# Queries projected feature-major, keys and values made ahead of the attention steps and fetched from DRAM

## What was changed

The transfers are issued by SyncE (`sp`). The queries are projected with features on the partitions (weights are the stationary factor, 256 token columns move), the first halves of the four heads in one block and the second halves in another, so that the rotation works on whole blocks. Eight transfers from SBUF to SBUF then put the halves of each head where the scores want them. The keys (as feature rows) and values of all heads and sequences are made and rotated before the first step, written to DRAM, and fetched for each step two steps ahead. The projection runs two steps ahead instead of one. The scores of the two pairs of heads have PSUM banks of their own until the routing starts. The loop over the middle steps is unrolled. The core of the diff:

```diff
+            def load_keys(n, g, b, c):
+                if n < B:
+                    sp.wait_ge(key_out[2 * b], 32)
+                    sp.wait_ge(key_out[2 * b + 1], 32)
+                    sp.wait_ge(val_out[b], 16)
+                else:
+                    sp.wait_ge(pv_ps, 2 * (n - B) + 2)
+                for h in range(2):
+                    sp.dma_start(kT[h * HD:(h + 1) * HD, c, :], k_all[b, g].rearrange("a e s -> (a e) s"))\
+                      .then_inc(kT_in[c], 16)
+                sp.dma_start(v_sb[:, c, :, :], v_all[b, :, :, g * HD:(g + 1) * HD].rearrange("t p n -> p t n"))\
+                  .then_inc(v_in[c], 16)
+
+            def queries(n, g, b, c):
+                sp.wait_ge(rope_add, n + 1)
+                if n >= 2:
+                    sp.wait_ge(score_ps, 2 * (n - 2) + 2)
+                for h in range(GH):
+                    for a in range(2):
+                        r = (h % 2) * HD + a * HALF
+                        sp.dma_start(qT[r:r + HALF, n % 2, h // 2, :], rot[h * HALF:(h + 1) * HALF, a, :])\
+                          .then_inc(qT_in[n % 2], 16)
...
+            RAW_STEPS = {3: 2, 7: 3, 11: 4, 14: 5, 17: 6, 20: 7}
+            SLOT_STEPS = (4, 5, 6, 8, 9, 10, 12, 13, 15, 16)
+            for n in range(STEPS):
...
+                if n + 2 < STEPS:
+                    load_keys(*at(n + 2))
+                    queries(*at(n + 2))
+                if n in RAW_STEPS:
+                    load_raw(RAW_STEPS[n])
+                if n in SLOT_STEPS:
+                    load_slot(RAW_SLOT + 1 + SLOT_STEPS.index(n))
...
+            def keys(j):
+                b, w = j // 2, j % 2
+                pe.wait_ge(kv_split, 1)
+                pe.wait_ge(hl_set, b + 1)
+                wait(pe, key_mul, j - 2)
+                f = slice(w * P, (w + 1) * P)
+                for a in range(2):
+                    for k in range(KD):
+                        mm = three(psum[:, KEY_BANK[j % 3], a * S:(a + 1) * S], k_hi[:, k, a, f], k_lo[:, k, a, f],
+                                   hT[:, b, 0, k, :], hT[:, b, 1, k, :], k == 0, k == KD - 1)
+                mm.then_inc(key_ps, 1)
+
+            def all_values(b):
+                pe.wait_ge(kv_split, 2)
+                wait(pe, val_set, 2 * b)
+                for t in range(2):
+                    tok = slice(t * P, (t + 1) * P)
+                    for k in range(KD):
+                        mm = three(psum[:, VAL_BANK + t, :], hT[:, b, 0, k, tok], hT[:, b, 1, k, tok],
+                                   v_hi[:, k, :], v_lo[:, k, :], k == 0, k == KD - 1)
+                    mm.then_inc(val_ps, 1)
...
-            def proj(i, g, b, c, t):
...
-                for k in range(KD):
-                    mm = three(psum[:, PJ + t, 0:QKV], hT[:, b, 0, k, tok], hT[:, b, 1, k, tok],
-                               *proj_weights(g, k), k == 0, k == KD - 1)
+            def proj(i, g, b, c):
+                pe.wait_ge(attw_split, g + 1)
+                if is_step(i, 0):
+                    pe.wait_ge(rope_T_set, 1)
+                wait(pe, rope_mul, i)
+                wait(pe, x1_set, i - 4)
+                for a in range(2):
+                    for k in range(KD):
+                        mm = three(psum[:, PJ, a * S:(a + 1) * S], *proj_weights(g, k, a),
+                                   hT[:, b, 0, k, :], hT[:, b, 1, k, :], k == 0, k == KD - 1)
                 mm.then_inc(proj_ps, 1)
-
-            def qkT(i, g, b, c):
...
             def scores(i, g, b, c, p):
                 m = 2 * i + p
-                pe.wait_ge(qT_set, i + 1)
-                pe.wait_ge(kT_set, i + 1)
-                wait(pe, exp_set, m)
+                if p == 0:
+                    pe.wait_ge(qT_in[i % 2], 16 * 2 * GH * (i // 2 + 1))
+                    pe.wait_ge(kT_in[c], 32 * (i // B + 1))
+                wait(pe, exp_set, m if routed(i) else m - 1)
...
             def output(i, g, b, c):
...
+                pe.wait_ge(rope_mul, min(i + 5, STEPS))
...
             def step(*now):
...
                 scores(*now, 0)
...
-                if more:
-                    proj(*after(*now), 0)
-                    proj(*after(*now), 1)
+                if not is_step(n, STEPS - 2) and not is_step(n, STEPS - 1):
+                    proj(*after(*after(*now)))
...
                 scores(*now, 1)
-                if more:
-                    qkT(*after(*now))
...
+            def columns(i, g, b, c):
...
+                x = psum[:, PJ, :].rearrange("p (a s) -> p a s", a=2)
+                dve.tensor_tensor(rc[:, :, :], x, rope_T[:, 0, None, :].to_broadcast([P, 2, S]), ALU.mult)
+                dve.tensor_tensor(rs_[:, :, :], x, rope_T[:, 1, None, :].to_broadcast([P, 2, S]), ALU.mult)\
+                   .then_inc(rope_mul, 1)
...
             def rope(i, g, b, c):
...
+                pool.wait_ge(rope_mul, i + 1)
+                if i:
+                    pool.wait_ge(qT_in[(i - 1) % 2], 16 * 2 * GH * ((i - 1) // 2 + 1))
+                pool.tensor_tensor(rot[:, 0, :], rc[:, 0, :], rs_[:, 1, :], ALU.subtract)
+                pool.tensor_tensor(rot[:, 1, :], rc[:, 1, :], rs_[:, 0, :], ALU.add).then_inc(rope_add, 1)
```

More of the change, by code:

```diff
@@ L38 @@
 WQ, WO = KD * QKV, 2 * D
+QF = GH * HD
+HALF = HD // 2
 EW = 3 * KD * D
@@ L176, in build @@
                 hn = etmp("hn", [P, 2, 2, D])
+                krc = xa[:, 0, :].rearrange("p (n a s) -> p n a s", n=2, a=2)
+                krs = xa[:, 1, :].rearrange("p (n a s) -> p n a s", n=2, a=2)
+                k_out = xTs[:, 0, :].rearrange("p (n a s) -> p n a s", n=2, a=2)
+                v_out = [kv_raw[:, n, :, :].rearrange("p (t g) n -> p t (g n)", t=2) for n in range(2)]
             exp_w = atmp("exp_w", [P, E, 3, KD, D])
@@ L237, in build @@
         hl_set = sem("hl_set")
+        kvw_in = sem("kvw_in")
+        kvh_set = sem("kvh_set")
+        kv_split = sem("kv_split")
+        rope_x_set = sem("rope_x_set")
+        rope_T_ps = sem("rope_T_ps")
+        rope_T_set = sem("rope_T_set")
+        key_ps = sem("key_ps")
+        key_mul = sem("key_mul")
+        key_add = sem("key_add")
+        key_out = [sem(f"key_out{j}") for j in range(2 * B)]
+        val_ps = sem("val_ps")
+        val_set = sem("val_set")
+        val_out = [sem(f"val_out{b}") for b in range(B)]
+        kT_in = [sem(f"kT_in{c}") for c in range(B)]
+        v_in = [sem(f"v_in{c}") for c in range(B)]
+        qT_in = [sem(f"qT_in{n}") for n in range(2)]
         attw_split = sem("attw_split")
@@ L329, in before, with routed, score_banks, score_bank @@
         def before(n, g, b, c):
-            if isinstance(n, int):
-                return at(n - 1)
-            return (n - 1, g, b - 1, c - 1) if b else (n - 1, g - 1, B - 1, B - 1)
+            return at(n - 1)
         def after(n, g, b, c):
-            if isinstance(n, int):
-                return at(n + 1)
-            return (n + 1, g, b + 1, c + 1) if b < B - 1 else (n + 1, g + 1, 0, 0)
+            return at(n + 1)
         def is_step(n, k):
-            return isinstance(n, int) and n == k
-        def run_steps(eng, step):
[L344 to L349, removed]
+            return n == k
+        ROUTED = LAST[2] + 2
+        def routed(n):
+            return n >= ROUTED
+        def score_banks(n, p):
+            return S_BANKS[0 if routed(n) else p]
+        def score_bank(n, p, h):
+            return score_banks(n, p).start + h
+        def run_steps(eng, step):
+            for n in range(STEPS):
                 step(*at(n))
         def home(g):
-            return g - (KV - HOMES) if isinstance(g, int) and g >= KV - HOMES else None
-        def proj_weights(g, k):
-            w = slice(k * QKV, (k + 1) * QKV)
+            return g - (KV - HOMES) if g >= KV - HOMES else None
+        def proj_weights(g, k, a):
+            w = slice((k * 2 + a) * P, (k * 2 + a + 1) * P)
             if home(g) is not None:
@@ L422, in _, with keys_out @@
             sp.dma_start(ffrow[:, :], ff_line.to_broadcast([P, D])).then_inc(ff_in, 16)
[L423 to L427, removed]
+            def keys_out(b):
+                for j in (2 * b, 2 * b + 1):
+                    sp.wait_ge(key_add, j + 1)
+                    for a in range(2):
+                        sp.dma_start(k_all[b, GH * (j % 2):GH * (j % 2) + GH, a, :, :], k_out[:, j % 2, a, :])\
+                          .then_inc(key_out[j], 16)
@@ L429, in _ @@
                 sp.dma_start(att_raw[:, :], attw[g]).then_inc(attw_in, 16)
[L430 to L435, removed]
+            keys_out(0)
+            values_out(0)
+            queries(*at(0))
+            load_keys(*at(0))
+            keys_out(1)
+            values_out(1)
+            queries(*at(1))
+            load_raw(1)
@@ L437, in batch @@
+            load_keys(*at(1))
+            keys_out(2)
+            values_out(2)
+            keys_out(3)
+            values_out(3)
             def batch(a, b):
@@ L547, in qkT, with rope_table @@
```

(128 more changed lines are left out.)

246 lines of the change are left out of this document (135 added, 111 removed).

## The program it belongs to

```python
h = _rms(x, ln_w)
q = (h @ wq).reshape(B, S, NHEADS, HEAD_DIM)      # 4, 256, 32, 64
k = (h @ wk).reshape(B, S, KVHEADS, HEAD_DIM)     # 8 heads
v = (h @ wv).reshape(B, S, KVHEADS, HEAD_DIM)
q, k = _rope(q, k)        # t1, t2 = halves of a head: (t1 cos - t2 sin, t2 cos + t1 sin)
k = jnp.repeat(k, g, axis=2); v = jnp.repeat(v, g, axis=2)
scores = jnp.where(causal, jnp.einsum('bqhd,bkhd->bhqk', q, k) / sqrt(64), -1e30)
o = jnp.einsum('bhqk,bkhd->bqhd', softmax(scores), v)
x = x + o.reshape(B, S, -1) @ wo                   # then the expert layer on x
```

## The kernel as it stood

| what | value |
|---|---|
| median of three executions | 564.77 us |
| profiled execution, its own time / its span | 566.57 us / 564.7 us |
| TensorE busy | 505.4 us (89%) |
| GpSimd, VectorE, ScalarE busy | 362.7, 303.0, 288.1 us |
| chain that ended last: TensorE, GpSimd, issue, VectorE, DMA, ScalarE | 62%, 12%, 9%, 8%, 4%, 3% |
| share of 16 DMA engines, hardware queue / software queue | 14.7% / 14.0% |
| granted TensorE clock, mean | 0.966 |

### One profiled run, no edit

One profiled execution on the slowest core, in us unless ns is written; L12 is line 12 of the kernel. 1 busy time (PEld: TensorE's weight loads), 2 busy tenths in 40 slices (PEclk: granted clock), 3 DMA queues, 4 the chain that ended last, 5 costly groups with the idle time before them and its releaser, 6 DMA issues.

```text
span 564.7 us, 10862 instructions
## 1 busy us (share of the span) xinstructions
PE 505.4 (89%) x3280; PEld 367.3 (65%) x3281; DVE 303.0 (54%) x853; ACT 288.1 (51%) x939; POOL 362.7 (64%) x469
## 2 busy tenths in 40 slices
PE   0887999999999999999999998958979999999960
PEld 0665777778877777777777767735546566565630
DVE  6765565555656655565565877663633343333321
ACT  4465656666666666666667656643513333333310
POOL 5217768576677867677665447245378888888860
PEclk9989999999999999999999999985989999999995
DMA  9902020020020202050100124013045555555458
GB/s 306 176 3 102 2 103 2 1 102 0 2 102 1 104 1 104 1 214 2 57 2 7 52 75 149 4 62 99 10 83 83 85 87 83 89 78 88 85 58 239
DMA packets 22414, 41.02 MB, mean 73 GB/s; under 512 B 3698, under 2 KB 17652, under 8 KB 22356
## 3 DMA queue, kind: packets, MB, share of 16 engines
q1 hardware_dynamic: 12260, 26.73, 14.7%
q0 software_dynamic: 9024, 12.71, 14.0%
q10 hardware_dynamic: 1088, 1.05, 0.6%
HBM read 29.87 MB, written 11.66 MB: 74 GB/s over the span
## 4 chain that ended last, share of the span: by engine, by line
PE 62%; POOL 12%; issue 9%; DVE 8%; DMA 4%; ACT 3%; SPq 1%; POOLq 0%; DVEq 0%; ACTq 0%
PE psum L796 14%; PE psum L493 6%; PE psum L583 6%; PE psum L818 6%; PE psum L608 5%; PE psum L494 5%; PE psum L495 5%; PE psum L595 5%; POOL rot L1542 4%; POOL prob L1553 4%; PE psum L558 3%; DMA acc<-o_sb,token 2%; PE psum L576 2%; PE psum L781 2%; ACT prob L916 2%
## 5 line engine op out<-in xcount | busy, mean ns | idle before, releaser
L1553 POOL TENSOR_TENSOR prob<-prob,rinv 128x256 f32<-128x256 f32 (+1 forms) x128 | 103.7, 832 | 70.1 <-DVE rinv L1155 70.1
L916 ACT ACTIVATE prob<-psum,nmax 128x128 f32<-128x128 f32 (+1 forms) x256 | 103.9, 421 | 52.7 <-DVE nmax L1148 52.7
L1542 POOL TENSOR_TENSOR rot<-rc,rs_ 128x160 f32<-128x160 f32 x128 | 63.8, 523 | 58.4 <-DVE rs_ L1138 58.1
L796 PE MATMUL psum<-exp_w,xtT 128*128 x188 | 94.1, 624 | 1.0 <-ACT xtT L1017 1.0
L1620 POOL DMA_INDIRECT acc<-o_sb,token x47 | 73.9, 1572 | 18.3 <-DVE o_sb L1439 8.9
L1148 DVE TENSOR_REDUCE nmax<-psum 128x2 f32<-128x256 f32 (+1 forms) x128 | 65.3, 552 | 25.7 <-PE psum L583 25.3
L1431 DVE TENSOR_TENSOR act_sb<-psum,sil 128x256 f32<-128x256 f32 x47 | 19.9, 424 | 77.0 <-ACT sil L1030 77.0
L583 PE MATMUL psum<-kT,qT 64*128 64x128 f32 (+1 forms) x512 | 60.0, 353 | 0.0
L924 ACT ACTIVATE pT<-psum 128x768 f32<-128x768 f32 x64 | 51.8, 810 | 10.7 <-PE psum L595 10.7
L608 PE MATMUL psum<-pT,v_sb 128*64 128x256 f32 (+1 forms) x512 | 56.4, 342 | 0.0
L595 PE MATMUL psum<-sm,prob 128*128 128x128 f32 x384 | 54.3, 277 | 0.7 <-POOL prob L1553 0.7
(11 more groups left out here) (191 smaller groups left out, 1059.2 us busy)
## 6 DMA issues: line engine op xcount, KB each, us to landing
exp_w<-in_expw SPq DMA_DIRECT2D x16, 768.0 KB, 5.5
att_raw<-in_attw SPq DMA_DIRECT2D x8, 640.0 KB, 3.8
total<-acc SPq DMA_DIRECT2D x8, 256.0 KB, 5.1
rows_out<-pay SPq DMA_DIRECT2D x4, 272.0 KB, 2.8
xTs<-in_xT SPq DMA_DIRECT2D x4, 256.0 KB, 4.6
acc<-y SPq DMA_DIRECT2D x4, 256.0 KB, 2.1
res<-total ACTq DMA_DIRECT2D x4, 256.0 KB, 2.3
rows_early<-pay SPq DMA_DIRECT2D x3, 256.0 KB, 2.2
```

The costliest lines, as they stand in the source:

```text
L796: mm = pe.matmul(psum[:, UP_BANK + par, :], xtT[:, par, k, :], exp_w[:, bass.ds(e, 1), 0:2, k, :], start=k == 0, stop=k == KD - 1)
L916: ins = act.activation(prob[:, p, h, keys], psum[:, S_BANK + h, keys], ACT.Exp, bias=nmax[:, p, t, h:h + 1], accum_out=rsum[:, p, t, h:h + 1])
L1542: pool.tensor_tensor(r[:, t, 0:GH + 1, a, :], c[:, t, :, a, :], s[:, t, :, 1 - a, :], ALU.add)
L1553: ins = pool.tensor_tensor(pr, pr, rinv[:, p, t, :, None].to_broadcast([P, 2, w]), ALU.mult)
```

## Measured

| | before | changed |
|---|---|---|
| median | 565.27 us | 600.00 us (593.13 to 604.32) |
| profiled execution, own time / span | 566.57 / 564.7 us | 593.13 / 591.2 us |
| TensorE busy | 505.4 us (89%) | 493.2 us (83%) |
| GpSimd, VectorE, ScalarE busy | 362.7, 303.0, 288.1 us | 340.0, 286.3, 267.3 us |
| mean granted TensorE clock | 0.966 | 0.936 |

What follows compares the result with a forecast made beforehand. TensorE was taken to bound the attention steps until a hand-over becomes the limit. 564.8 - 42 (steps) + 22.6 (keys and values ahead) + 3 = 548, a little less idle at the joints giving 547 us; 80% range 533 to 564.

Steps and rivals of the forecast that it cites:

- what a step can be: Attention steps: a step of 9.9 us becomes about 8.55 us; 32 x 1.33 = 42 us leave.
- transposes 0.63: Each of the 32 attention steps: six transposes of the rotated tiles leave TensorE, 0.63 us.
- columns 0.7: Projection in each step: 12 matmuls at 256 columns in place of 384, 12 x 0.06 = 0.7 us less.
- So what leaves TensorE there leaves the time: Attention steps: TensorE sets the pace, busy 99.86 of 100 us, so its savings shorten the time until a hand-over limits.
- lost slack: Chain maximum, exponential, normalise, transpose in the steps: under 1 us of slack left, 1 to 3 us taken in all.
- the length of one landing: Step transfers, asked two steps ahead, needed about 8 us after issue; an expert slot in front lands in 5.5 us, fits.
- hand-overs: Ahead of the steps: splitting key and value weights on GpSimd mostly hides, but hand-overs may add 1 to 4 us.
- the strongest way to slower: Eleven small transfers a step come late, hold steps at 9.9 us: 587 us; slower by over 1% had chance 0.12.
- the work ahead: Ahead of the steps, little overlapped: key matmuls 11.3 us and value matmuls 11.3 us on TensorE, 22.6 us in all.

## Afterwards

### Why the prediction was wrong

**Main cause.** The forecast was 547 us; the kernel took 598.8. SyncE sends for the attention weights of each next head group at the end of an iteration, behind the key, value and query transfers. In step 12 the load left 7.8 us after its buffer was free, where in the kernel before it left 0.03 us after. GpSimd, which does its work in a fixed order, waits for these weights with the normalising of the softmax behind it. These waits sum to 35.6 us in six pieces; in steps 4 to 26 TensorE waited 23.7 us for normalised blocks, and its granted clock over those steps fell from 1.00 to 0.95. With the weight loads issued first in their iteration, and the expert slots (768 KB loads) moved so that none stands before them, the kernel took 574.4 us; with the loads as late and the slots unmoved, but GpSimd's split of the weights placed behind the normalising, it took 582.8. The 10.9 us that still separate 574.4 from the kernel before lie ahead of step 4, where 31.0 us more are spent, against 20.1 us less in steps 4 to 26 and 4.5 us less behind them (in the profiled executions, which lie 6.4 us apart).

**Right: what a step can be.** The prediction made a step 1.33 us shorter (transposes 0.63, columns 0.7) and 8.55 us long. Undisturbed steps measured 8.55 to 8.57 us, with TensorE busy throughout, where a step of the kernel before took 9.92.

**Wrong: that steps reach it.** The failed step was "So what leaves TensorE there leaves the time", with "1 to 3 us in all" for lost slack. It multiplied 1.33 us by 32 steps; measured, steps 4 to 26 took 3.0 us more than before instead of 31 us less. Of these missing 34 us, 23.7 are TensorE's waits for normalised blocks and the other 10 a slower clock, as its 207.6 us of busy time would have been about 198 at the forecast 1.33 us a step. The estimate looked at whether the query transfers would be ready, and at the length of one landing (5.5 us), but not at the weight loads in SyncE's list, nor at what stands behind their consumer. The queue's order put them behind the queries, whose own start hangs on the scores of the current step, where in the kernel before the load followed the previous split directly. With the loads early the same steps took 20.1 us less than before. The rest of the 31 us is nearly all found in that kernel: TensorE stood still for 9.2 us, 6.5 of them waiting for the low parts of the weights, which the projection two steps ahead wants one step sooner, and 2.7 for the normalising, and its clock was 0.99. The sum of the forecast was also short by itself: it allowed 1 to 4 us for hand-overs and 1 to 3 us for slack, and added 3 us for both. That is a slip of a few us, and not what failed.

**Half right: the strongest way to slower.** The prediction named eleven small transfers a step on one queue, "with slots of 5.5 us between them", that come late and hold the steps at 9.9 us, and gave 587 us. The queue was the right place, the victim was not: over steps 4 to 26 TensorE's waits name no query transfer, only the normalised blocks (23.7 us). The late party was the weights. With the eight query transfers of a step made two of the same bytes, on top of early weights, the time fell by another 5.1 us, from 574.4 to 569.3: the count of transfers has a price of its own, a small one. The Trainium skill, in Perfetto Trace Analysis, section What "DMA-bound" means, counts an issuing engine whose track is solid with DMA slices as a bound of its own, apart from the data movement. The trace agrees in part: query, key and value transfers took 4.97 + 1.11 + 0.59 = 6.7 us of SyncE's 8.6 us a step while the DMA share was 0.5, and what was lost came from the order of that list more than from its fullness.

**A term it lacked: the clock.** Behind the stall in step 12 the granted clock was 0.81 over the next step: projection matmuls started 0.21 us apart at 1.2 GHz and 0.12 us apart once back at 2.4 GHz. That step took 10.28 us with TensorE never idle, 1.7 us over the undisturbed one. A stall of 3.8 us so cost 6.2 us in the two steps (4.5 + 1.7 us). The Trainium skill, in Perfetto Trace Analysis, section Matmul Optimizations, says that the engine scales its power with its utilization, so that matmuls should run back to back in batches. The trace agrees here, as the clock was down behind the idle stretch of 3.8 us and back at 1.00 in the step after.

**Right in size, for the wrong reason: the work ahead.** Forecast 22.6 us of TensorE plus 1 to 4 us; the first scores came 19.7 us later, with TensorE busy for 18.7 us more ahead of them, and steps 0 to 3 took another 7.2 us. That the two together lie near the forecast is in part luck. In steps 0 to 3 TensorE stood still for 14.4 us before normalised blocks, of which the longest wait, 11.4 us, falls where GpSimd stood 9.2 us for a store of keys with the normalising behind it. And the start is not set by TensorE's work alone: with 96 of its 144 matmuls for keys and values left out, and early weights, the first scores stayed at 60.7 us and the time at 573.8 us (574.4 with them). There a copy on ScalarE waited for a store of values (12.9 us of TensorE idle). And when the stores of keys and values were put earlier in SyncE's order, the first step grew from 16.7 to 20.0 us, as the fetches of the next keys came later, and the time stayed at 598.8 us.

**What stays open.** How much of steps 0 to 3 each of the early waits costs was not separated, and the chain of stores ahead of the steps was not taken away alone. The move of the expert slots was not run without the early weight loads, so its share of the 24.4 us is not known; the later split, which left them alone, gave back 16.0. Loads on a second queue were not tried.

### What to carry to other kernels

When transfers move onto a queue that already carries loads, list the queue in its order and ask of every load, old ones too, which instruction it now follows and what stands behind its consumer in that engine's program. A shorter step makes this worse: the same issuing time, about 0.6 us a transfer in this queue, is a larger share of it. Before counting a saving times the number of steps, count the steps in which something else than the common work happens.

### What the runs showed of the hardware

- Where one transfer directly followed another, issuing it took SyncE in the changed kernel mostly 0.5 to 0.6 us, whether it moved 32 rows of 1 KB (0.62 us each in a run of eight), 128 rows of 1 KB (0.57, in the kernel with two query transfers) or a slot of 768 KB (0.58). The count of transfers set the issuing time, not their bytes.
- The same load of 640 KB of weights took 0.33 us to issue in the kernel before and 0.35 us with the weight loads first, where in both SyncE had paused ahead of it, and 0.58 us in the changed kernel right behind the query transfers. Why is open.
- GpSimd's add or subtract of 128x256 elements took 0.72 us against 0.52 us at 128x160, so two instructions of 0.72 us rotate the queries of a step where four of 0.52 and two of 0.3 us rotated queries and keys: 1.4 us in place of 2.7 us, for two thirds of the elements (512 a partition in place of 768).
- Small transfers from SBUF to SBUF landed 1.8 us after issue in the median, and 3.8 us at most in steady steps, with slots of 768 KB on the same queue.
